# Decoder layer on one core: the q and k stacks fetched by one DMA each, in partitions 28 to 99

## The diff under test

The three DMAs for q and three for k become one each, of 288 KB, with k first. The rows of the three replicas interleave: of the 72 rows, three neighbours hold the same row of k, and the matching rows of the three parts of q. The 72 rows start at partition 28, so that the causal rows stand in partitions 0 to 27 and 100 to 124; the patterns for them are built by four selects on whole tiles, one more that fills the last partitions, and two copies of partitions 96 to 127. All banks in `HOME` are assigned anew, and some waits go: those of steps whose bank wait comes later anyway, and those for a second user. The order of the steps of each engine stays as it is, and so do the loads at the start.

```diff
-REPLICA_DMAS = 2 * 16 * PARTS
+STACK_DMAS = 2 * 16
+FIRST = 28
+TAIL = 96
...
-    "scores": "7375127346416464464006263177462347453702725737411561374136154741",
+    "scores": "1571272165064510565266761074143766234717236734347752251262075664",
...
-            def part_rows(parts):
-                return bass.AP(parts.tensor, parts.offset, [[HEADS * P, PARTS * HD], [1, HEADS * P]])
+            def part_rows(parts, step):
+                return bass.AP(parts.tensor, parts.offset, [[HEADS * P, PARTS * HD], [step, PARTS], [1, HEADS * P]])
...
-                for c in range(PARTS):
-                    rows = slice(c * PARTS * HD, (c + 1) * PARTS * HD)
-                    sp.dma_start(q_stack[rows, r, :, :], part_rows(scratch[b, PARTS + c:2 * PARTS + c])).then_inc(S["stacked_%d" % r], 16)
-                    sp.dma_start(k_stack[rows, r, :, :], part_rows(scratch[b, 0:PARTS])).then_inc(S["stacked_%d" % r], 16)
+                sp.dma_start(k_stack[FIRST:FIRST + QROWS, r, :, :], part_rows(scratch[b, 0:PARTS], 0)).then_inc(S["stacked_%d" % r], 16)
+                sp.dma_start(q_stack[FIRST:FIRST + QROWS, r, :, :], part_rows(scratch[b, PARTS:2 * PARTS], P * P)).then_inc(S["stacked_%d" % r], 16)
...
-                nc.gpsimd.affine_select(out=rows_q[:], in_=flat[:, 0, :], compare_op=ALU.not_equal, fill=MASKED, base=QROWS,
+                nc.gpsimd.affine_select(out=rows_q[:], in_=flat[:, 0, :], compare_op=ALU.not_equal, fill=MASKED, base=0,
...
-                nc.gpsimd.affine_select(out=rows_k[:], in_=flat[:, 1, :], compare_op=ALU.is_ge, fill=0.0, base=QROWS - 1,
+                nc.gpsimd.affine_select(out=rows_k[:], in_=flat[:, 1, :], compare_op=ALU.is_ge, fill=0.0, base=-1,
...
-                pool.wait_ge(S["mask_rows"], 2)
-                nc.gpsimd.affine_select(out=rows_k[:], in_=rows_k[:], compare_op=ALU.is_ge, fill=1.0, base=SROWS - 1,
+                nc.gpsimd.affine_select(out=rows_end[:, 0, :], in_=flat[:, 0, :], compare_op=ALU.not_equal, fill=MASKED, base=QROWS,
+                                        pattern=[[1, P]], channel_multiplier=-1).then_inc(S["mask_rows"], 1)
+                nc.gpsimd.affine_select(out=rows_end[:, 1, :], in_=flat[:, 1, :], compare_op=ALU.is_ge, fill=0.0, base=QROWS - 1,
+                                        pattern=[[1, P]], channel_multiplier=-1).then_inc(S["mask_rows"], 1)
+                pool.wait_ge(S["mask_rows"], 4)
+                nc.gpsimd.affine_select(out=rows_end[:, 1, :], in_=rows_end[:, 1, :], compare_op=ALU.is_ge, fill=1.0, base=SROWS - 1,
                                         pattern=[[0, P]], channel_multiplier=-1).then_inc(S["mask_rows"], 1)
+                pool.wait_ge(S["mask_rows"], 5)
+                nc.gpsimd.tensor_copy(rows_q[TAIL:P, :], rows_end[TAIL:P, 0, :]).then_inc(S["mask_rows"], 1)
+                pool.wait_ge(S["mask_rows"], 6)
+                nc.gpsimd.tensor_copy(rows_k[TAIL:P, :], rows_end[TAIL:P, 1, :]).then_inc(S["mask_rows"], 1)
+                pool.wait_ge(S["mask_rows"], 7)
...
-                after_all(pool, (ready, k + 1), (used, k - 1))
...
             def att_values(k):
                 b = k % 2
-                after(pe, "max_v", k + 1)
                 after(pe, "att_kept", 2 * (k + 1))
...
             def att_back(k):
                 b = k % 2
-                after(pe, "att_vT", k + 1)
                 bank_free(pe, "att_back", k)
...
                 after(act, "qkv_rest", k + 1)
+                after(act, "parts_saved_%d" % b, 32 * (k // 2))
...
-                dve.wait_ge(S["mask_rows"], 3)
+                dve.wait_ge(S["mask_rows"], 7)
```

More of the change, by code:

```diff
@@ L30 @@
 HOME = {
[L31 to L45, removed]
-    "w_m0": "1",
-    "w_gate": "2",
-    "scores": "7375127346416464464006263177462347453702725737411561374136154741",
@@ L49 @@
[L49 to L68, removed]
+    "w_gru": "0",
+    "gru_turn": "1201771743674436",
+    "gru_gates": "0207153501412613",
+    "ctx_turn": "1354377036675027",
+    "gru_turn_back": "3552001667651252",
+    "w_qkv": "4",
+    "w_kq": "2",
+    "w_ox": "2",
+    "qkv_turn": "4435516247376771",
@@ new lines @@
+    "qk_project": "4435506116431121",
+    "ctx_project": "2324540141053726",
+    "v_project": "5232351554551454",
+    "w_ei": "1",
+    "w_ej": "2",
+    "w_up": "0",
+    "w_m0": "1",
+    "w_gate": "3",
+    "scores": "1571272165064510565266761074143766234717236734347752251262075664",
+    "w_out": "5",
+    "w_m1": "7",
+    "max_turn": "4642420762741766",
+    "probs": "0707454044115342136403635142532713532577252336677747245075610701",
+    "att_values": "4563662524355261",
+    "att_back": "3666052474106206",
@@ new lines @@
+    "att_turn": "3516055374176206",
+    "att_project": "4714175515702207",
+    "ffn_turn": "2427657674104240",
+    "ffn_gate": "2344663242007241",
+    "ffn_up": "4203335170621010",
+    "ffn_down": "4166413170477040",
+    "xat_turn": "4257565517261555",
+    "xat_scores": "4272233531571405",
+    "xat_turn_probs": "4174363550470447",
+    "xat_values": "4764766175010447",
+    "moe_turn": "3753756662215444",
+    "moe_logits": "3742212700745444",
+    "moe_experts_0": "7551237617575505",
+    "moe_experts_1": "7267620717507450",
@@ L165, in decoder_layer @@
         rows_k = sb("rows_k", [P, P], BF16)
+        rows_end = sb("rows_end", [P, 2, P], BF16)
         flat = sb("flat", [P, 2, P], BF16)
@@ L254, in after @@
                 eng.wait_ge(S[name], n)
-        def after_all(eng, *waits):
-            for name, n in waits:
-                after(eng, name, n)
         held = {}
@@ L289, in load_ctx @@
                 load(ctx_sb[:, tiles, :], ctx[tiles].rearrange("b s d -> s b d"), "ctx_in_%d" % n)
[L291 to L308, removed]
+            def load_wg():
+                load(raw[:, R_GRU, :], Wg, "w_in_a")
@@ new lines, in load_wd, with load_bias, load_norm_q, load_xk @@
+            def load_wd():
+                load(raw[:, R_GRU + 2, :], Wd, "w_in_a")
+            def load_bias(n):
+                load_column(3 + n, (bg, bv, bd)[n], "w_col_a")
+            def load_norm_q():
+                load_column(1, w_attn, "w_col_q")
+            def load_xk():
+                load(raw_xk[:], xWk, "w_in_x")
+            def load_xq():
+                load(raw_xq[:], xWq, "w_in_x")
+            def load_xv():
+                load(raw[:, R_XWV, :], xWv, "w_in_o")
+            def load_wo():
+                load(raw[:, R_WO, :], Wo, "w_in_o")
@@ new lines, in load_norm_f, with load_gate, load_up, load_wi @@
+            def load_norm_f():
+                load_column(2, w_ffn, "w_col_f")
+            def load_gate():
+                load(raw[:, R_GATE:R_GATE + FF, :], Wgate.rearrange("(n p) k -> p n k", p=P), "w_in_g")
+            def load_up():
+                load(raw[:, R_UP:R_UP + FF, :], Wup.rearrange("(n p) k -> p n k", p=P), "w_in_u")
+            def load_wi():
+                load(raw[:, R_WI:R_WI + EXPERTS, :], Wi.rearrange("e d h -> d e h"), "w_in_e")
+            def load_wm():
+                load(wmo_sb[:], Wmo.rearrange("e h d -> h e d"), "w_in_m")
@@ L310, in load_out, with load_mask, load_wr, load_xbv @@
             def load_out():
                 load(raw[:, R_OUT:R_OUT + FF, :], Wout.rearrange("p (n k) -> p n k", k=P), "w_in_out")
-            def load_small():
+            def load_mask():
                 load(mask_sb[:], mask, "w_small")
+            def load_wr():
                 load(wr_sb[:], Wr, "w_small")
+            def load_xbv():
                 load(xbv_sb[:], xbv.rearrange("(a n) -> a n", a=1).to_broadcast([P, P]), "w_small")
@@ L320, in parts_save @@
                 if k >= 2:
-                    sp.wait_ge(S["stacked_%d" % ((k - 2) % RING)], REPLICA_DMAS * ((k - 2) // RING + 1))
+                    sp.wait_ge(S["stacked_%d" % ((k - 2) % RING)], STACK_DMAS * ((k - 2) // RING + 1))
                 sp.wait_ge(S["qkv_hi"], k + 1)
@@ L355, in store @@
                 sp.dma_start(out[k], x_all[:, k, 0:P]).then_inc(S["stored"], 16)
+            load_x(0)
+            load_wg()
+            load_wd()
+            load_bias(0)
+            load_bias(1)
+            load_bias(2)
+            load_norm_q()
+            load_x(1)
+            load_ctx(0)
+            load_xk()
+            load_xq()
+            load_xv()
+            load_wo()
+            load_x(2)
+            load_norm_f()
+            load_gate()
+            load_up()
+            load_wi()
+            load_wm()
             load_ctx(1)
@@ L374, in _ @@
             parts_save(5)
-            load_small()
+            load_mask()
+            load_wr()
+            load_xbv()
             max_stack(3)
@@ L459, in causal_tiles, with power @@
                                         pattern=[[0, 4], [-1, P]], channel_multiplier=1).then_inc(S["causal"], 1)
-            def power(src, dst, ready, k, rsd, used):
-                after_all(pool, (ready, k + 1), (used, k - 1))
+            def power(src, dst, rsd):
```

(69 more changed lines are left out.)

## The computation

```python
def layer(x, ctx, mask):
    h = x + min_gru(rmsnorm(x))            # scan over the 128 rows
    h = h + sliding_attn(rmsnorm(h))       # 16 heads of width 8, causal, window 128
    h = h + glu_ffn(rmsnorm(h))            # silu(gate) * up, 512 wide
    x = layernorm(x + h)
    x = layernorm(x + xattn(x, ctx, mask)) # one head, 128 keys
    return layernorm(x + moe(x))           # 8 experts, the best 2

def sliding_attn(x):
    q, k, v = split(x @ Wqkv.T)            # 16 heads, width 8
    s = q @ k.T / sqrt(8)
    s = where(causal, s, min)
    return (softmax(s) @ v) @ Wo.T
```

## The kernel as it stood

| | before |
|---|---|
| time, median of 3 runs | 226.62 us (226.37 to 227.07) |
| span of the profiled execution (the page has no other time of it) | 224.5 us |
| TensorE busy | 207.8 us, 93% |
| VectorE busy | 183.7 us, 82% |
| ScalarE busy | 172.1 us, 77% |
| GpSimd busy | 140.3 us, 62% |
| chain that ended last: TensorE, VectorE, DMA, queue of SyncE | 49%, 14%, 9%, 8% |
| of it the transfers into `k_stack` | 4.7% |
| TensorE idle for a transfer into the stacks, whole run | 1.3 us, 3 times |
| granted TensorE clock, mean | 0.994 |
| issues into `q_stack` and `k_stack` from the scratch | 48 and 48, 96 KB each |

### Its profile

How to read it: one execution, slowest core, us unless ns; L and a number is a source line. 1 busy time by engine, 2 the same in 40 slices (tenths; PEclk the granted TensorE clock), 3 DMA queues, 4 the chain that set the end, 5 groups by cost and what they waited for, 6 DMA issues and landing times.

```text
span 224.5 us, 6962 instructions
## 1 busy us (share of the span) xinstructions
PE 207.8 (93%) x2170; PEld 173.5 (77%) x2170; DVE 183.7 (82%) x667; ACT 172.1 (77%) x663; POOL 140.3 (62%) x302
## 2 busy tenths in 40 slices
PE   7889999999999999999999999999989999998840
PEld 3568988999988799799778988798786899884310
DVE  3573775579879789988998999989988897999984
ACT  4799988987798796889699889986668867646730
POOL 5464535637568775777468766975648847547452
PEclk9999999999999999999999999999999999999997
DMA  4988745555742324002400555445460000000001
GB/s 99 252 256 191 181 110 134 149 149 137 172 107 52 105 55 108 0 7 49 108 1 4 123 140 127 109 116 102 127 154 13 5 25 15 16 0 1 12 23 35
DMA packets 33716, 20.05 MB, mean 89 GB/s; under 512 B 20497, under 2 KB 31249, under 8 KB 33681
## 3 DMA queue, kind: packets, MB, share of 16 engines
q1 hardware_dynamic: 32992, 19.35, 34.2%
q10 hardware_dynamic: 688, 0.26, 0.4%
HBM read 14.16 MB, written 5.24 MB: 86 GB/s over the span
## 4 chain that ended last, share of the span: by engine, by line
PE 49%; DVE 14%; DMA 9%; SPq 8%; issue 7%; ACT 7%; POOL 5%; POOLq 0%; DVEq 0%; ACTq 0%
PE ps L966 8%; DMA k_stack<-qk_scratch 5%; PE ps L931 5%; PE ps L843 4%; PE ps L1048 4%; SPq L276 4%; PE ps L898 4%; PE ps L920 4%; PE ps L989 4%; DMA ctx_sb<-in_ctx_dram 3%; PE ps L900 2%; PE ps L877 2%; PE ps L857 2%; DVE acc L2488 2%; ACT probs L1707 2%
## 5 line engine op out<-in xcount | busy, mean ns | idle before, releaser
L2373 DVE TENSOR_REDUCE neg_max<-ps 128x4 f32<-128x512 f32 x64 | 43.1, 677 | 4.7 <-PE ps L900 4.4
L1707 ACT ACTIVATE probs<-ps 128x512 f32<-128x512 f32 x64 | 38.4, 606 | 4.8 <-PE ps L920 4.5
L464 POOL TENSOR_TENSOR lrs<-mv,neghalf 128x1 f32<-128x1 f32 x48 | 26.5, 553 | 24.0 <-DVE mv L2418 8.4
L464 POOL TENSOR_TENSOR rs<-ss,neghalf 128x1 f32<-128x1 f32 x48 | 27.1, 567 | 20.7 <-ACT junk L1626 20.5
L966 PE MATMUL ps<-xT,guT 128*128 128x128 f32 x256 | 34.0, 276 | 0.0
L1048 PE MATMUL ps<-w_moe,y2T 128*128 128x512 f32 x64 | 32.6, 599 | 0.4 <-ACT terms L1786 0.4
L966 PEld LDWEIGHTS ps<-xT,guT 128*128 128x128 f32 x256 | 31.2, 192 | 0.3
L524 POOL TENSOR_SCALAR_AFFINE_SELECT probs<-probs 128x600 f32<-128x600 f32 x32 | 24.2, 758 | 8.1 <-ACT probs L1707 7.8
L898 PE MATMUL ps<-k_stack,q_stack 125*128 125x128 bf16 x256 | 24.9, 219 | 1.3 <-DMA k_stack<-qk_scratch 1.3
L920 PE MATMUL ps<-q_stack,k_stack 128*128 128x128 bf16 x256 | 24.8, 219 | 0.0
L920 PEld LDWEIGHTS ps<-q_stack,k_stack 128*128 128x128 bf16 x256 | 18.8, 99 | 3.8 <-issue 2.3
(11 more groups left out here) (156 smaller groups left out, 584.9 us busy)
## 6 DMA issues: line engine op xcount, KB each, us to landing
q_stack<-qk_scratch SPq DMA_DIRECT2D x48, 96.0 KB
k_stack<-qk_scratch SPq DMA_DIRECT2D x48, 96.0 KB
qk_scratch<-qk_parts SPq DMA_DIRECT2D x16, 192.0 KB, 2.2
ctx_sb<-in_ctx_dram SPq DMA_DIRECT2D x4, 256.0 KB, 3.5
qk_scratch<-qk_parts SPq DMA_DIRECT2D x16, 64.0 KB, 2.4
out_dram<-x_all SPq DMA_DIRECT2D x16, 64.0 KB, 1.6
x_all<-in_x_dram SPq DMA_DIRECT2D x2, 256.0 KB, 3.1
raw<-in_L_ffn_Wi_dram SPq DMA_DIRECT2D x1, 512.0 KB, 6.0
```

Source lines behind the costliest of these rows:

```text
L464: nc.gpsimd.tensor_tensor(dst, src, neghalf[:], ALU.pow).then_inc(S[rsd], 1)
L1707: nc.scalar.activation(probs[:, b, n, :, :], view("probs", 4 * k + n), ACT.Exp, scale=HD ** -0.5).then_inc(S["att_p"], 1)
L2373: nc.vector.tensor_reduce(neg_max[:, b, QUARTER * n:QUARTER * n + QUARTER], view("scores", 4 * k + n), AX_X, ALU.max, negate=True).then_in ...
```

## A guess before measuring

The prediction took TensorE and VectorE as fullest, with stack transfers binding late in the run. Three earlier stack landings, 2.2 us, with the start mostly hidden and the bank map tenths either way, gave 224.4 us, range 221.3 to 227.4.

## Timing with the edit

The kernel now needs 1.2% more time.

The changed kernel takes 229.28 us (median of 6 runs, 228.39 to 230.10) against 226.50 us (225.87 to 227.07) for the kernel before on the same chip. The ratio is 1.0116, 95% interval 1.0091 to 1.0141: 1.2% slower, where 1% faster was forecast.

The account below looks back on a forecast made before the run.

Parts of the forecast that it names:

- the new bank map and the dropped waits move TensorE by some tenths either way: On TensorE, the new bank assignment and removed waits were to shift it some tenths of a us, faster or slower.
- TensorE and VectorE are fullest, and the stacks are late only near the end: From 145 to 160 us TensorE is busy 14.77 and VectorE 13.86 of 15 us; stacks arrive late only late on.
- The last issue starts 1.6 us earlier, and 0.7 to 1.2 us of that is earlier landing: Per tile, two k-stack issues instead of six start the last about 1.6 us earlier; 0.7 to 1.2 us lands earlier.
- Three links, 2.2 us in all: Transfers into the k stack make some three links of the wait chain; gain 2.1 to 3.6 us, taken as 2.2.
- What is won at the stacks reaches the end: From the late stacks to the kernel's end, the 2.2 us gain was counted in full in the forecast time.
- The start, 0.4 us late and hidden: At the start, GpSimd's extra selects and copies delay its first power some 0.4 us, most of it hidden.
- The strongest way to the other side, fewer engines of the DMA for 72 rows: At the stacks, 72 rows may use fewer DMA engines; three landings each 0.5 us later give about 228 us; slower 0.20.

Follow-up runs that it names:

- the last experiment: Changed kernel with all waits of before put back and 52 of the 539 fills of its bank map moved to free banks: 228.07 us, ratio 1.0093.

## Afterwards

### Why the prediction missed

The prediction said 224.4 us, faster by some 2.2 us; the kernel became slower by 2.8 us. Its step that failed is the sentence that the new bank map and the dropped waits move TensorE by some tenths either way. That term was given no number from any row, and it is the largest of the change. The main cause of the slowdown is the new bank map: with that map alone put into the kernel before, it took 230.58 us against 226.32, ratio 1.0212 (1.0159 to 1.0265). With the waits dropped as well the ratio was 1.0159 (1.0102 to 1.0216), so the loss is the map's. The stacks alone, on the old banks, were faster: 225.46 us, ratio 0.9968 (0.9948 to 0.9988).

How the map costs it is shown in part. Every TensorE step waits until the reader of what its bank held before is done. In the new map a bank is filled again after 5 steps in the median, where it was 7, and 203 of 531 refills come within four steps instead of 110. In the trace of the map alone, 58 steps start just after their bank came free, with 8.5 us of waits, against 24 and 4.0 us before (42 with 6.7 us against 18 with 4.0, if the start of a step's first matmul is taken). One of them is the gates of tile 12, which stand behind a copy of `att_vT` that they have no use for and lose 0.4 us. Moving the waiting fills to free banks took these waits down to 3.4 us and below those of the kernel before. It brought the ratio only from 1.0212 to 1.0130, and with the two DMAs the kernel was still at 228.07 us (ratio 1.0093). With the six DMAs part of the rest was a wait for the stacks that came in its place, 2.6 us instead of 0.3 in the profiled run. With two DMAs a remainder of about 1.6 us stays, the span of the profiled run with the moved fills above that with the stacks alone. In that trace the waits for data are 12.3 us, against 10.5 us in the kernel before; what makes the data late is not explained.

The other steps, in their order:

- *TensorE and VectorE are fullest, and the stacks are late only near the end.* Right. With the stacks alone TensorE's matmuls ran within 0.2 us of those of the kernel before up to 150 us, then 1.5 us ahead at 167 us.
- *The last issue starts 1.6 us earlier, and 0.7 to 1.2 us of that is earlier landing.* Too much. The busy share of 0.75 that the second figure leaned on was that of a single half microsecond; the five from 149.0 to 151.5 us had 0.00, 0.11, 0.61, 0.75 and 0.63. An issue of 72 rows takes 0.8 us and not 0.36, so the last one started 0.85 us after the first instead of 1.99, only 1.1 us earlier. The first packets also came later after the first issue: 1.58 us in the changed kernel and 0.93 us before, for tile 13. From the first issue to the last packet this tile took 5.37 us and 5.22 us, tile 12 4.48 and 4.43. There was a clear gain only for the last two tiles: 5.19 against 5.70 us for tile 14, one of whose issues had taken 1.88 us in the kernel before, and 4.42 against 5.53 us for tile 15.
- *Three links, 2.2 us in all.* The mechanism is right, the term was mis-sized (and 2.1 us was the low end of the prediction's own range): the stacks alone gave 0.9 us in the medians, since the gain of 1.5 us at 167 us was half lost at the last stack, which took 6.6 us from issue to scores.
- *What is won at the stacks reaches the end, which the sum took for granted.* Right for the stacks alone, 0.68 us ahead at 198 us and at the end. In the changed kernel the tail lost another 0.65 us between 198 us and the end. One step there, a transpose at 206.78 us, stood behind ScalarE's reading of `terms` from the bank that it was to fill.
- *The start, 0.4 us late and hidden.* Right: the first power came at 4.62 instead of 4.20 us, and at 20 us TensorE of the kernel with the stacks alone was 0.18 us ahead.
- *The strongest way to the other side, fewer engines of the DMA for 72 rows.* It did not come. The 64 DMAs that fell away took 768 packets with them (32992 and 32224 in the queue) at the same bytes, twelve for each, which fits twelve ends for a DMA of either size. The semaphore of a stack's buffer shows the same: 13 updates for each DMA, of 24 rows as of 72. By the Trainium skill, "DMA: Bandwidth & Descriptors", section "Why a DMA increments its semaphore by 16 and not by 1", the number of engines that a DMA uses is the largest up to 16 that divides the slowest dimension of both sides, twelve for 24 rows and for 24 against 72; the trace agrees by those 768 packets and by the 13 updates, twelve and one more.

A warning, though not the price, could have been read from the two maps, by counting the TensorE steps between a fill and the next fill of the same bank.

### What to carry to other kernels

A table that assigns PSUM banks (or any shared buffers) is part of the schedule: when a diff rewrites it, count how soon each buffer is filled again, old and new, before the visible change is priced. Test such a change alone, since here it hid a gain of 0.3% behind a loss of 1.6 to 2.1%. Putting several DMAs into one saves issues, but not in proportion: what counts is the time from the first issue to the last packet, and for four of the last six tiles that moved by less than 0.2 us.

### What the runs showed of the hardware

- The issue of a DMA took longer with more rows: 0.30 to 0.40 us for 24 rows of 4 KB (one of 96 took 1.88), 0.76 to 0.83 us for 72 (one of 32 took 0.95), and the first packet came 0.93 and 1.58 us after the issue had begun (tile 13). The 144 packets of 4 KB of a tile took 0.24 us each in the mean with six DMAs and 0.20 us with two.
- A bank wait is short each time and still moves the end: the map alone lost 4.26 us by the last matmul, with no single step above 0.7 us. The Trainium skill, "PSUM — Partial Sum Buffer", section "PSUM bank collisions raise a hardware error", asks, in the simple version of its rule, for a semaphore by bank even where two engines touch different bytes; that it is needed no run here shows, and what it costs when the bank is wanted early they do: 0.49 us instead of 0.11 between two matmuls at the gates of tile 12.
- The granted clock differed between runs of the slower kernels. The changed kernel's six runs were 228.39 to 228.68 us at a mean granted clock of 0.991 to 0.992 and 229.88 to 230.10 us at 0.983 to 0.985; twelve runs of the kernel before, taken with the last experiment, were all at 0.988 to 0.994. The profile is of a run at 0.991, so what precedes the lower clock was not seen; by spans of like clock the loss is 2.4 us. The clock is not the whole of it: with the bank map and the dropped waits alone, two runs at 0.993 took 228.65 and 230.28 us.
